# Moving part of the first range's products and joining the last transposes

**Profile.** How to read it: one execution, slowest core, us unless ns; L and a number is a source line. 1 busy time by engine, 2 the same in 40 slices (tenths; PEclk the granted TensorE clock), 3 DMA queues, 4 the chain that set the end, 5 groups by cost and what they waited for, 6 DMA issues and landing times.

```text
span 109.9 us, 2652 instructions
## 1 busy us (share of the span) xinstructions
PE 52.0 (47%) x1236; PEld 43.7 (40%) x1236; DVE 93.9 (85%) x65; ACT 13.8 (13%) x18; POOL 7.2 (7%) x12
## 2 busy tenths in 40 slices
PE   0087000000069967000029995502989705998771
PEld 0085000000069956000029994401646305988550
DVE  0269949899898957989899999999999999999941
ACT  4269993000000000000000000100000000001000
POOL 8900000000000000000000000020000000001020
PEclk9999999999999999755555599975599985589999
DMA  4999999999999999999999999999999999999500
GB/s 66 382 417 473 417 425 455 388 462 425 417 455 388 461 425 410 453 388 421 425 429 425 412 425 408 425 435 417 412 412 412 412 412 402 396 398 381 192 1 1
DMA packets 6458, 42.20 MB, mean 384 GB/s; under 512 B 784, under 2 KB 2320, under 8 KB 4144
## 3 DMA queue, kind: packets, MB, share of 16 engines
q1 hardware_dynamic: 6368, 41.95, 92.5%
q10 hardware_dynamic: 80, 0.10, 0.4%
HBM read 42.04 MB, written 0.00 MB: 383 GB/s over the span
## 4 chain that ended last, share of the span: by engine, by line
DMA 55%; PE 24%; DVE 12%; SPq 3%; issue 3%; ACT 0%
DMA raw<-wfts 45%; PE acc L372 11%; PE acc L362 11%; DMA raw<-bfts 10%; DVE raw L299 9%; SPq L205 3%; DVE raw L308 3%; SPq L203 1%; PE p_x L398 0%; PE p_l1w L354 0%; PE p_x L405 0%; DVE mixed L322 0%; ACT b_sums L259 0%; PE p_y L412 0%; DVE y_out L330 0%
## 5 line engine op out<-in xcount | busy, mean ns | idle before, releaser
L308 DVE STREAM_TRANSPOSE raw<-raw 128x2560 f32<-128x2560 f32 x16 | 44.6, 2824 | 6.1 <-DMA raw<-wfts 6.1
L299 DVE STREAM_TRANSPOSE raw<-raw 128x2560 f32<-128x2560 f32 (+6 forms) x36 | 45.2, 1325 | 0.2 <-DMA raw<-bfts 0.2
L362 PE MATMUL acc<-raw,w_diag 128*32 128x128 f32 x640 | 23.0, 314 | 37.5 <-DVE raw L308 34.8
L362 PEld LDWEIGHTS acc<-raw,w_diag 128*32 128x32 f32 x640 | 21.7, 129 | 38.7 <-issue 24.2
L372 PE MATMUL acc<-raw,w_diag 128*32 128x128 f32 (+3 forms) x528 | 23.3, 339 | 11.5 <-DVE raw L299 10.3
L372 PEld LDWEIGHTS acc<-raw,w_diag 128*32 128x32 f32 x528 | 17.1, 127 | 17.1 <-DVE raw L299 11.5
L254 ACT COPY w_diag<-w_cols 32x640 f32<-32x640 f32 x8 | 10.4, 1344 | 1.1 <-DVE w_cols L277 1.1
L257 ACT COPY w_sums<-acc 128x256 f32<-128x256 f32 x1 | 0.4, 372 | 53.4 <-PE acc L362 53.4
L228 POOL TENSOR_TENSOR mixed<-w_sums,mix 128x256 f32<-128x256 f32 x1 | 0.7, 728 | 65.7 <-ACT w_sums L257 65.7
L272 DVE COPY to_all<-small 32x128 f32<-32x128 f32 x1 | 0.7, 710 | 4.9 <-DMA small<-params 4.9
L224 POOL MEMSET w_diag<- 128x5120 f32 x1 | 4.4, 4354 | 0.0
(11 more groups left out here) (46 smaller groups left out, 14.6 us busy)
## 6 DMA issues: line engine op xcount, KB each, us to landing
raw<-wfts SPq DMA_DIRECT2D x7, 2560.0 KB, 30.9
raw<-bfts SPq DMA_DIRECT2D x9, 1280.0 KB, 20.8
raw<-bfts SPq DMA_DIRECT2D x6, 640.0 KB, 15.1
raw<-wfts SPq DMA_DIRECT2D x2, 1280.0 KB, 7.5
raw<-bfts SPq DMA_DIRECT2D x4, 480.0 KB, 17.4
raw<-bfts SPq DMA_DIRECT2D x4, 320.0 KB, 15.0
raw<-bfts SPq DMA_DIRECT2D x4, 240.0 KB, 12.2
raw<-bfts SPq DMA_DIRECT2D x4, 160.0 KB, 9.3
```

The costliest lines, as they stand in the source:

```text
L299: return nc.vector.transpose(part, part)
L308: nc.vector.transpose(part, part).then_inc(rows_turned, 1)
L362: done = nc.tensor.matmul(acc[0][j * Q:(j + 1) * Q, group * HALF_T * Q:(group + 1) * HALF_T * Q], w_diag[:, b].rearrange("p q s o -> p (q ...
```

**Starting point.**

| what | us |
|---|---|
| time, median of 3 runs (lowest, highest) | 111.39 (111.25, 111.46) |
| the profiled execution's own time | 111.68 |
| its span | 109.9 |
| VectorE busy | 93.9 |
| TensorE busy, matmul | 52.0 |
| VectorE's unbroken run of the last 27 transposes | 81.95 to 105.10 |
| busy sum of four transposes of 960 columns | 4.3 |
| the same of 640 columns | 3.0 |
| the same of 480 columns | 2.3 |
| ScalarE's copy of the first half's sums, start and length | 98.87, 0.28 |
| VectorE's mixing of the second half's sums, start and length | 106.06, 0.30 |

**Reference program.**

```python
# wfts, bfts: 1024 x 5120; ft_w: 4 x 5120; all float32
w = jnp.einsum('bf,of->bo', wfts, ft_w) + ft_b
b = jnp.einsum('bf,of->bo', bfts, ft_w) + ft_b
acc = stm * jnp.concatenate([w, b], axis=1) + (1.0 - stm) * jnp.concatenate([b, w], axis=1)
l1_x = jnp.clip(acc, 0.0, 1.0)
l2_x = jnp.clip(jnp.einsum('bi,oi->bo', l1_x, l1_w) + l1_b, 0.0, 1.0)
return jnp.einsum('bi,oi->bo', l2_x, l2_w) + l2_b
```

**Modification.** Of tiles 0 to 3, the 30 blocks of the first range are no longer multiplied ahead; they are multiplied together with those of tiles 4 to 7, eight tiles (256 columns) in one matmul. The remaining 50 blocks go in five equal steps. Of the first half of the features, the last 32 blocks are multiplied in four parts of eight, each held back until 1, 3, 4 or 5 of the 27 pieces are turned. The pass ahead of the seventh tile has 16 blocks instead of 24. In the last range VectorE turns two tiles by one instruction, 2 x 160 columns, after both have landed. The first half's small layers work on 32 partitions x 128 columns instead of 128 x 32, one matmul in place of four, and the sums of wfts and the bias enter before the first step.

```diff
@@ -34,16 +34,20 @@
 FIRST_PIECES = 2 * HALF_T - 1
 
 
-SPREAD = ((0, 20), (20, 20), (40, 20), (60, 10), (70, 10))
+
+FIRST_BLOCKS = RANGES[0][1]
+KEPT = ((1, 48, 8), (3, 56, 8), (4, 64, 8), (5, 72, 8))
+SPREAD = ((30, 10), (40, 10), (50, 10), (60, 10), (70, 10))
 STEPS = (*((FIRST_PIECES - 1 + i, first, blocks, 0, HALF_T) for i, (first, blocks) in enumerate(SPREAD)),
-         *((FIRST_PIECES + (i + 1) * HALF_T, first, blocks, HALF_T, HALF_T)
-           for i, (first, blocks) in enumerate(RANGES)))
-
-FIRST_DONE = len(SPREAD) - 1
+         (FIRST_PIECES + HALF_T, 0, FIRST_BLOCKS, 0, TILES),
+         *((FIRST_PIECES + (i + 2) * HALF_T, first, blocks, HALF_T, HALF_T)
+           for i, (first, blocks) in enumerate(RANGES[1:])))
+
+FIRST_DONE = len(SPREAD)
 X1_FIRST, X2_FIRST, Y_FIRST = range(FIRST_DONE + 2, FIRST_DONE + 5)
 
 
-AHEAD_B, AHEAD_T = 24, 6
+AHEAD_B, AHEAD_T = 16, 6
...
-        x1_raw = sb("x1_raw", [P, GN])
...
+        x1_raw = sb("x1_raw", [Q, N // 2])
...
+        first_out = out.rearrange("(h t q r) o -> h q t (r o)", h=2, q=NQ, r=Q)[0]
...
             act.wait_ge(first_summed, 1)
             nc.scalar.copy(b_sums[:], acc[1][:, 0:N // 2]).then_inc(first_copied, 1)
             act.wait_ge(x1_first_sum, 1)
-            nc.scalar.copy(x1_raw[:], p_x1[0][:, 0:GN]).then_inc(x1_first_copied, 1)
+            nc.scalar.copy(x1_raw[:], p_x1[0][0:Q, 0:N // 2]).then_inc(x1_first_copied, 1)
             act.wait_ge(x2_first_sum, 1)
-            nc.scalar.copy(x2_raw[:], p_x2[0][:, 0:GN]).then_inc(x2_first_copied, 1)
+            nc.scalar.copy(x2_raw[:], p_x2[0][0:Q, 0:N // 2]).then_inc(x2_first_copied, 1)
             act.wait_ge(y_first_sum, 1)
-            nc.scalar.copy(y_raw[:], p_y[0][0:PAIRS, 0:GN]).then_inc(y_first_copied, 1)
+            nc.scalar.copy(y_raw[:], p_y[0][0:NQ, 0:N // 2]).then_inc(y_first_copied, 1)
             act.wait_ge(y_first_ready, 1)
-            act.dma_start(halves[0], y_out[0][:]).then_inc(first_stored, 16)
+            act.dma_start(first_out, y_out[0][:].rearrange("q (t r) -> q t r", r=Q)).then_inc(first_stored, 16)
...
-            for i, piece in enumerate(PIECES):
+            for i, piece in enumerate(PIECES[:-HALF_T]):
                 dve.wait_ge(tail_loaded[i], 16)
                 turn(1, *piece).then_inc(tail_turned, 1)
+
+            for i in range(len(PIECES) - HALF_T, len(PIECES), 2):
+                dve.wait_ge(tail_loaded[i], 16)
+                dve.wait_ge(tail_loaded[i + 1], 16)
+                first, blocks, tile = PIECES[i]
+                part = raw[1][:, tile:tile + 2, first * Q:(first + blocks) * Q]
+                nc.vector.transpose(part, part).then_inc(tail_turned, 2)
...
+            def add_groups_first(side):
+                return nc.tensor.matmul(p_x1[0][0:Q, 0:N // 2], cols[:, C_SEL:C_SEL + Q], mixed[side][:, 0:N // 2],
+                                        start=side == 0, stop=side == 1)
+
+            def layer1_first():
+                return nc.tensor.matmul(p_x2[0][0:Q, 0:N // 2], l1_diag[0:Q, 0:NQ].rearrange("p q h -> p (q h)"),
+                                        x1[0][:], start=False, stop=True)
+
+            def layer2_first():
+                return nc.tensor.matmul(p_y[0][0:NQ, 0:N // 2], l2_diag[0:Q, 0:NQ], x2[0][:], start=True, stop=True)
+
+
+            def add_groups(side):
+                for g in range(GROUPS):
+                    t = HALF_T + g
+                    last = nc.tensor.matmul(p_x1[1][g * Q:(g + 1) * Q, 0:GN], cols[:, C_SEL:C_SEL + Q],
+                                            mixed[side][:, t * Q:(t + 1) * Q], start=side == 0, stop=side == 1)
+                return last
+
+            def layer1():
+                for g in range(GROUPS):
+                    part = slice(g * Q, (g + 1) * Q)
+                    last = nc.tensor.matmul(
+                        p_x2[1][part, 0:GN],
+                        l1_diag[part, g * NQ:(g + 1) * NQ].rearrange("p q h -> p (q h)"), x1[1][part, :],
+                        start=False, stop=True)
+                return last
+
             pe.wait_ge(w_ready, 2 * NQ)
             for group in range(2):
                 pe.wait_ge(rows_turned, (group + 1) * TILES - 1)
@@ -389,46 +433,30 @@
             multiply(0, AHEAD_B, HALF_B // 2 - AHEAD_B)
             multiply(0, 0, AHEAD_B, AHEAD_T, TILES - AHEAD_T)
             pe.wait_ge(tiles_turned, TILES + 1)
-            multiply(0, HALF_B // 2, HALF_B // 2).then_inc(unit_done, 1)
-
-
-            def add_groups(h, side, start=False, stop=False):
-                for g in range(GROUPS):
-                    t = h * HALF_T + g
-                    last = nc.tensor.matmul(p_x1[h][g * Q:(g + 1) * Q, 0:GN], cols[:, C_SEL:C_SEL + Q],
-                                            mixed[side][:, t * Q:(t + 1) * Q], start=start, stop=stop)
-                return last
-
-            def layer1(h):
-                for g in range(GROUPS):
-                    part = slice(g * Q, (g + 1) * Q)
-                    last = nc.tensor.matmul(
-                        p_x2[h][part, 0:GN],
-                        l1_diag[part, g * NQ:(g + 1) * NQ].rearrange("p q h -> p (q h)"), x1[h][part, :],
-                        start=False, stop=True)
-                return last
-
-            def layer2(h):
-                return nc.tensor.matmul(p_y[h][0:PAIRS, 0:GN], l2_diag[:], x2[h][:], start=True, stop=True)
+            multiply(0, HALF_B // 2, KEPT[0][1] - HALF_B // 2)
+            for pieces, first, blocks in KEPT:
+                pe.wait_ge(tail_turned, pieces)
+                multiply(0, first, blocks)
+
+
+            pe.wait_ge(cols_ready, 1)
+            pe.wait_ge(w_mixed, 1)
+            add_groups(0)
+            pe.wait_ge(l1_ready, 1)
+            add_l1_bias_first()
 
             for i, (pieces, *part) in enumerate(STEPS):
                 if i == X1_FIRST:
-                    pe.wait_ge(w_mixed, 1)
                     pe.wait_ge(first_mixed, 1)
-                    pe.wait_ge(cols_ready, 1)
-                    pe.wait_ge(mix_ready, 2)
-                    add_groups(0, 0, start=True)
-                    add_groups(0, 1, stop=True).then_inc(x1_first_sum, 1)
-                    add_groups(1, 0, start=True)
-                    pe.wait_ge(l1_ready, 1)
-                    add_l1_bias(0)
+                    add_groups_first(0)
+                    add_groups_first(1).then_inc(x1_first_sum, 1)
                 if i == X2_FIRST:
                     pe.wait_ge(x1_first_ready, 1)
-                    layer1(0).then_inc(x2_first_sum, 1)
+                    layer1_first().then_inc(x2_first_sum, 1)
                 if i == Y_FIRST:
                     pe.wait_ge(l2_ready, 1)
                     pe.wait_ge(x2_first_ready, 1)
-                    layer2(0).then_inc(y_first_sum, 1)
+                    layer2_first().then_inc(y_first_sum, 1)
                 if i == FIRST_DONE + 1:
 
                     pe.wait_ge(first_copied, 1)
@@ -438,11 +466,11 @@
                     last.then_inc(first_summed, 1)
             last.then_inc(b_summed, 1)
             pe.wait_ge(b_mixed, 1)
-            add_groups(1, 1, stop=True).then_inc(x1_sum, 1)
+            add_groups(1).then_inc(x1_sum, 1)
             pe.wait_ge(x1_ready, 1)
-            layer1(1).then_inc(x2_sum, 1)
+            layer1().then_inc(x2_sum, 1)
             pe.wait_ge(x2_ready, 1)
-            layer2(1).then_inc(y_sum, 1)
+            nc.tensor.matmul(p_y[1][0:PAIRS, 0:GN], l2_diag[:], x2[1][:], start=True, stop=True).then_inc(y_sum, 1)
 
 
 def kernel(r_wfts, r_bfts, r_stm, L0_rec_ft_w, L0_rec_ft_b, L0_rec_l1_w, L0_rec_l1_b, L0_rec_l2_w, L0_rec_l2_b):
```

More of the change, by code:

```diff
@@ L118, in evaluate @@
         b_sums = sb("b_sums", [P, N // 2])
-        x1_raw = sb("x1_raw", [P, GN])
[L120 to L124, removed]
+        x1_raw = sb("x1_raw", [Q, N // 2])
+        x2_raw = sb("x2_raw", [Q, N // 2])
+        y_raw = sb("y_raw", [NQ, N // 2])
+        x1 = [sb("x1_0", [Q, N // 2]), sb("x1_1", [P, GN])]
+        x2 = [sb("x2_0", [Q, N // 2]), sb("x2_1", [P, GN])]
+        y_out = [sb("y_out0", [NQ, N // 2]), sb("y_out1", [PAIRS, GN])]
         acc = [ps(f"acc{s}", [P, 512]) for s in range(SIDES)]
@@ L237, in _ @@
             pool.wait_ge(y_first_copied, 1)
-            nc.gpsimd.tensor_scalar(y_out[0][:], y_raw[:], cols[0:PAIRS, C_L2B:C_L2B + 1], None,
+            nc.gpsimd.tensor_scalar(y_out[0][:], y_raw[:], cols[0:NQ, C_L2B:C_L2B + 1], None,
                                     ALU.add).then_inc(y_first_ready, 1)
@@ L351, in _, with add_l1_bias_first @@
                                  start=True, stop=False)
[L353 to L357, removed]
+            def add_l1_bias_first():
+                nc.tensor.matmul(p_x2[0][0:Q, 0:N // 2], l1b_all[:, 0:NQ].rearrange("k a m -> k (a m)"),
+                                 one_row[:, 0:N // 2], start=True, stop=False)
```

(2 more changed lines are left out.)

**After the run.** Slower: a run takes 0.82% more time than it did.

The changed kernel takes 112.43 us (median of 6 runs, 112.26 to 112.64) against 111.56 us (6 runs) for the kernel before: ratio 1.0082, 95% interval 1.0062 to 1.0101. The profiled executions have spans of 110.8 and 109.9 us.

A forecast was written before the change was run, and what follows sets the result against it. TensorE, which ends last behind VectorE, was taken as the bound: VectorE done at 104.9, then 0.3 us of passes and about 0.27 latency, ending 105.4 to 105.5 instead of 106.04, 0.6 us less. Predicted 110.8 us, range 110.4 to 111.5.

The forecast's parts named there:

- the next steps then follow VectorE instead of lagging: TensorE's steps after the eight-tile one, 1.2, 0.9 and 0.6 us, keep up with VectorE; TensorE ends near 105.4 to 105.5.
- The store of the first half: The first half's store was to issue near 105.7 us and land before the last store.
- 0.2 us off VectorE's end by joining the transposes: VectorE's last range: two transposes of 320 columns, 0.8 us, replace four of 160, 1.0 us; end 104.9 instead of 105.10.
- The step on the clock: TensorE, given 32 blocks spread over its idle stretch, runs the eight-tile step at full clock instead of falling to half.
- The rival that was named as the strongest way to a slower end: TensorE's clock falls in gaps; eight-tile step over 6 us, end near 106.8, time 112.1; slower by over 0.2%: 0.14.
- its own busy sums: VectorE's pieces counted back from 105.10 by the table's busy sums, to date the eight-tile step's readiness at 97.4 us.
- at most: TensorE's eight-tile step of 256 columns: at most twice the 1.78 us of 120 full-clock passes, 3.2 to 3.6 us.
- The gain: TensorE's end, near 105.4 to 105.5 us instead of 106.04: 0.6 us less.
- What follows the mixing is left alone: The stretch from the mixing to the store was taken as untouched by the change.

**Why the prediction was wrong.**

The forecast was 110.8 us, 0.6 us less than the 111.39 us measured for the kernel before at that time; measured was 112.43 us, 0.87 us slower than the 111.56 us of the kernel before.

**Main cause.** TensorE takes its matmuls in program order, and in the changed kernel the last small layer of the first half stands ahead of its last step of big products and gets its input too late. The change delays that input twice over: the first half's sums are ready at 101.17 us instead of 98.85, since part of them now comes out of the eight-tile step, and GpSimd needs 0.64 and 0.63 us for its two clamps instead of 0.32 and 0.32, since the tiles are 32 partitions x 128 columns instead of 128 x 32. The input came at 105.72 us and the last step ended at 106.80, 1.3 us behind VectorE's end. In the kernel before, the input was ready at 104.79, before TensorE came to that layer at 104.97. Issuing that one layer behind the last step took the time from 112.43 to 111.90 us, 0.53 of the 0.87 us lost; giving the small layers their old layout, with the sums still late, took it to 111.81. The other 0.34 us is VectorE's later end, told below. The Trainium skill, "TensorE: Matmul & The Clock Gate", section "Step-by-step: what each phase is for", says that matmuls stay in program order and that only weight loads are pulled ahead. The trace agrees: the last step's passes wait from VectorE's end at 105.50 to 106.16, behind the small layer.

**The failed step: "the next steps then follow VectorE instead of lagging".** It priced the big products, which came out nearly as forecast, and counted the first half's small layers only as a store that would be out in time. It did not ask when each waiting matmul between the steps gets its input, and it put the new layout of these layers at nothing. The chain is serial, through ScalarE, GpSimd and TensorE twice, and could be laid out beforehand; but the price of a clamp in the new shape (0.64 us against 0.32) stands in no row of the kernel before, and with the old layout the chain was done at 104.50 us and held up nothing. The store of the first half, forecast for 105.7 us, was issued at 107.33.

**The step "0.2 us off VectorE's end by joining the transposes" failed in its sign.** It took the two transposes at 0.4 us each, from the busy time of the plain 320-column form, and expected no idle time between them. Each does last about 0.5 us, but the second starts 0.85 us behind the first, so VectorE ended at 105.50 us instead of 105.10. By itself, in the kernel before, the joining cost 0.34 us (111.84 us, ratio 1.0033, interval 1.0022 to 1.0044). In the changed kernel it was hidden behind the small layer: undoing it alone left 112.44 us. With the small layer moved as well it was worth 0.34 us. Both undone, the kernel took 111.56 us, a ratio of 1.0002 (0.999 to 1.0014), so these two make up the whole loss within that interval. Why the second of two joined transposes starts so late was narrowed down only: it is not a second wait (one wait in place of two left 0.86 us); it is not the landing of the last piece, which was there 0.5 to 0.6 us before the second one started, while a single transpose behind the same waits started 0.2 us after the landing; and single transposes behind a joined one follow without idle time. What VectorE does in that time stays open.

**The step on the clock was right.** The bursts of spread products kept TensorE at the full clock, 2.4 GHz (granted clock 1.00), from 84 to 107.5 us, where the kernel before ran at 1.2 GHz (0.50) from about 90 to 97. The rival that was named as the strongest way to a slower end, the clock falling in the gaps, did not happen. The eight-tile step started at 97.50 us. The forecast said 97.4, but its own busy sums, 3.0, 2.3, 1.6 and 1.0 us counted back from 105.10, give 97.2. The step took 3.67 us, 0.1 more than the forecast's "at most", and the first half's sums came at 101.17 instead of 100.8.

**The gain was sized too high.** The last step takes 0.64 us behind VectorE's end at best, not 0.57, and in the six runs in which the small layer no longer held it up, the mixing starts 0.71 to 0.72 us behind that end, against 0.96 in the kernel before. So with VectorE's end as it was, about 0.25 us were to be had. Of the 0.6 us forecast, 0.2 came from the joined transposes and the other 0.4 from this. Even the 0.25 us did not show in the time: the best variant, with the small layer moved and only one pair of transposes joined, took 111.48 us against 111.50. VectorE's end varies by 0.2 us between executions of equal VectorE code (105.04 us with the last tiles turned singly, 105.27 with the small layer moved as well, where one piece landed late), and the profiled execution of the kernel before was 0.18 us above its median of 111.50; whether a gain of 0.1 us is left is not settled.

**"What follows the mixing is left alone" was off by 0.12 us.** From the mixing to the issue of the last store the changed kernel took 2.17 us against 2.05. TensorE's clock fell to half after 107.5 us in that execution, and two groups of small matmuls took 0.38 and 0.30 us instead of 0.31 and 0.24. The kernel before kept the full clock there. With the last range turned tile by tile and nothing else undone, TensorE's end was nearly as late, but the clock fell only after 108 us, and the same groups took 0.31 and 0.25 us. Why it falls earlier in one execution was not tested.

**What to carry to other kernels.**

When work is merged or delayed on an in-order engine, list every small matmul that stands between the big steps and write down when its input arrives, through all the engines that make it; a layer whose result is not urgent belongs behind the last urgent step, and moving it cost nothing here (2.05 us from the mixing to the issue of the last store, as in the kernel before). The busy time of an instruction does not say how soon the next can start, so a fused instruction is priced from a run of that very form, two in a row. And with two limits stacked, undoing the hidden one alone shows nothing: undo them singly and together.

**What the runs showed of the hardware.**

- Two transposes of 2 x 160 columns by one instruction each, one behind the other, start 0.84 to 0.86 us apart in five kernels, with 0.34 to 0.38 us idle between them, while plain ones of 320 columns take 1.6 us for four. A plain transpose of 160 columns starts 0.41 us behind a joined one. One wait in place of two changes nothing (0.86 us), and the last piece had landed 0.5 to 0.6 us before the second one started; a single transpose behind both waits started 0.2 us after its piece had landed. What the engine does in that time was not found.
- GpSimd's time for such small tiles goes with the columns and not with the elements: 0.32 us for 128 partitions x 32 columns, 0.63 us for 32 partitions x 128, both 4,096 elements; its last addition took 0.37 us for 16 x 32 and 0.60 us for 4 x 128, both 512. The Trainium skill, "GPSIMD Engine Reference", section "2. Architecture", says that each of the eight cores owns 16 partitions; on 32 partitions two of them have work. The numbers here agree, with a fixed part on top, since four times the columns took twice the time.
- TensorE kept its full clock through seven bursts with gaps of 0.2 to 0.6 us between them: 1.39 to 1.68 us busy in each 2 us from 86 to 98 us.
